# Layer A moved ahead of layer C in each half, every middle tile split in SBUF and turned by DMA, delta taken through its 16 ranks

## The chip, the cores and the metric

The kernel runs on one core of a Trainium2 chip. The metric is the device time of one execution in microseconds (us): the median over runs of the same program. The profile is of one such execution; its span runs from the first to the last instruction, and the device time is a little longer than the span.

The engines are named as in the profile: PE (TensorE, matmuls; PEld is its weight loads), DVE (VectorE), ACT (ScalarE), POOL (GpSimd), SP (SyncE, which here only issues transfers). Each runs its own instructions in the order in which the program has them, and waits at semaphores for the others.

## The reference

Two sequences of 2048 tokens, 256 channels, pass through three residual layers in float32:

```python
x = x + 0.5 * ffn(layernorm(x), w_gate, w_up, w_down)     # layer A
x = x + ssm(layernorm(x), ...)                            # layer B
x = x + 0.5 * ffn(layernorm(x), w_gate, w_up, w_down)     # layer C, the same weights

ffn(x):  h = silu(x @ wg.T) * (x @ wu.T);  return h @ wd.T          # 256 -> 768 -> 256
ssm(x):  x_in, z = split(x @ in_proj.T)                             # 256 -> 2 x 512
         xc = causal depthwise conv (4 taps) of x_in, plus bias
         dt_r, Bm, _ = split(xc @ x_proj.T, [16, 144])              # 16 ranks, 128 states
         delta = clip(softplus(dt_r @ dt_proj.T + dt_b), 0.001, 0.1)
         A_bar = exp(delta * A);  B_bar = (A_bar - 1) / A * Bm
         h[t] = A_bar[t] * h[t-1] + B_bar[t]                        # scan over the tokens
         y = (h @ C_proj.T + xc * D) * silu(z);  return y @ out_proj.T
```

## The kernel before, in words

The work goes in tiles of 512 tokens: four tiles for each of the two sequences, taken in turn. The program is a row of "halves", numbered h. In half h, layer B works on one tile, layer C on the tile whose layer B ran one half earlier, and layer A on the tile whose layer B comes one half later. So a middle half (h = 1 to 6) holds one tile's worth of each of A, B and C. What runs ahead of half 1 is written out in the table `FIRST` (weights are loaded, cast and turned there too), what runs after half 6 in `FINAL`; these tables, and `ORDER` for the middle halves, give PE's order. The orders of DVE, ACT and POOL are written out by hand in a function `half` for each engine.

Names in the tables: ix0 to ix3 and iz0 to iz3 are the eight 128-row pieces of in_proj (6 matmuls of 512 columns each: high and low halves of the 16-bit split times high and low weights), gate0 to up5 the twelve pieces of a feed-forward layer (4 matmuls each), xp0 and xp1 the two products out of x_proj (12 matmuls each: xp0 gives delta before the softplus with x_proj and dt_proj multiplied together beforehand, xp1 gives Bm), cp0 to cp3 the float32 products with C_proj, down00 to down11 and out00 to out11 the products onto tokens. A name is followed by its layer.

- Each of these products but the ones onto tokens takes the next of four PSUM banks, `q`; it waits until the reader of the product four earlier has read its bank. The products onto tokens use two banks `dp`.
- Layernorm: DVE takes statistics, POOL the inverse root (`root`, L420), DVE the normalised tile `xn` (`normalize`, L911), a single buffer for all three layers.
- For B and C, PE then turns `xn` (8 float32 transposes, L1484, into two PSUM banks `tp`), ACT reads the high 16-bit half off them (`xh`, L578) and DVE the low half (`xl`, L920). For A the split is made in SBUF, before turning: ACT writes the high half of `xs` (L586), DVE the low half (L930), and two DMA transposes bring them to `xt` (L392).
- Feed-forward: ACT the silu `sg`, DVE `h` (L943), ACT its high half `hh` (L604), POOL its low half `hl` (L432).
- Convolution: ACT `xc` and `xi`, DVE the other three taps (L968), ACT the high half `xch` (L629), POOL the low half `xcl` (L439).
- Delta: DVE adds the bias (`sp`, L982), ACT exp and log, DVE `dl`, `da`, a series `ser`, the products `sp` and `bb`, the scan `hs` (L1025). DVE `yu` (L1039) and POOL (L447) make the input of out_proj.
- Residuals on DVE: L954.

Of the kernel before, what the change touches and what calls it, by code (L numbers as in the profile page):

```python
# [36 lines left out]
TAPS = 4  # L37
EPS = 1e-5
# [23 lines left out]
ORDER = (("iz0", "B"), ("ix0", "B"), ("ix1", "B"), ("ix2", "B"), ("turn0", "C"), ("iz1", "B"), ("turn1", "C"),  # L62
# [28 lines left out]

FINAL = (("iz0", "B", 7), ("ix0", "B", 7), ("ix1", "B", 7), ("ix2", "B", 7), ("turn0", "C", 7),
# [59 lines left out]
class Half:  # L152
# [41 lines left out]
def macaron(nc, x, in_w, conv_w, conv_b, xp_w, dt_w, dt_b, a_log, d_skip, c_w, out_w, wg, wu, wd, out):  # L194
    with ExitStack() as ctx:
# [6 lines left out]
        def sem(name):  # L202
# [19 lines left out]
        XT = sb("xt", [P, 2, NB, KD, P], F16)  # L222
# [14 lines left out]
                          for name, w in (("st", [6]), ("mv", [2]), ("ve", []), ("rs", [])))  # L237
        NEGH = sb("negh", [P, NB])
# [10 lines left out]
        WXH = [sb(f"wxh{n}", [P, IC, N], F16) for n in range(2)]  # L249
        WXL = [sb(f"wxl{n}", [P, IC, N], F16) for n in range(2)]  # L250
# [51 lines left out]
        NTS = SZ[0][:, 3, :]  # L302
# [24 lines left out]
        dtt_ready = sem("dtt_ready")  # L327
        small = sem("small")
# [5 lines left out]
                                                  for name in ("st_ready", "mv_ready", "ve_ready", "rs_ready"))  # L334
        negh_ready = sem("negh_ready")
# [12 lines left out]
        sz_ready, yu_half, yu_ready = sem("sz_ready"), sem("yu_half"), sem("yu_ready")  # L348
        pc_ready, ep_ready, sp_ready = sem("pc_ready"), sem("ep_ready"), sem("sp_ready")
# [1365 lines left out]
```

## Time and profile before

| what | value |
|---|---|
| times of three runs | 528.2, 530.04, 530.41 us; median 530.04 us |
| the profiled execution | 528.34 us, span 526.5 us |
| PE busy | 495.4 us, 94% of the span |
| DVE, ACT, POOL busy | 415.4, 279.3, 235.7 us |
| granted clock, mean | 0.987 of 2.4 GHz |
| ahead of half 1, halves 1 to 6, after them | 94.8, 354.1, 77.6 us |

The first line of a stretch in a view says how long an engine was busy in it; the chain of waits says which of them the end hung on. Matmuls overlap, so a matmul's own duration is longer than its share of the time.

### The profile page before, as it was taken

How to read it: one execution, taken by the hardware profiler on the slowest of the kernel's cores; microseconds unless marked ns; L12 is line 12 of the kernel's file. 1: busy time of each engine (PE TensorE's matmuls, PEld its weight loads, DVE VectorE, ACT ScalarE, POOL GpSimd, SP SyncE). 2: the span in 40 equal slices, each digit the busy share in tenths (PEclk: the TensorE clock that was granted, in tenths of full speed). 3: DMA queues.
4: the chain of work that ended last, by engine and by line, in shares of the span. 5: the costliest groups of instructions: out<-in, count | busy, mean ns of one | idle time of the engine just before them, and what ended most of it. 6: DMA issues, size and time to landing. Idle time of an engine off the chain costs nothing.

```text
span 526.5 us, 7720 instructions
## 1 busy us (share of the span) xinstructions
PE 495.4 (94%) x2657; PEld 292.6 (56%) x2657; DVE 415.4 (79%) x841; ACT 279.3 (53%) x472; POOL 235.7 (45%) x216
## 2 busy tenths in 40 slices
PE   2789988999999999999999999999999999999686
PEld 2346436646584457646574556646584557645444
DVE  4888996897879977997879877997879877787442
ACT  5384871477408671577408671577408671575032
POOL 1232237164733737163733735163733737163422
PEclk9898999999999999999999999999999999999979
DMA  8401000002020022003020112002020011000001
GB/s 294 130 0 43 2 0 2 0 2 42 21 61 2 9 34 81 1 1 42 23 60 1 20 23 81 1 2 41 24 60 1 18 26 42 1 1 21 20 1 42
DMA packets 27240, 16.84 MB, mean 32 GB/s; under 512 B 15264, under 2 KB 26528, under 8 KB 27184
## 3 DMA queue, kind: packets, MB, share of 16 engines
q1 hardware_dynamic: 26368, 15.26, 11.3%
q8 instruction: 40, 0.66, 0.5%
q10 hardware_dynamic: 816, 0.79, 0.5%
q14 instruction: 16, 0.13, 0.1%
HBM read 8.71 MB, written 4.19 MB: 24 GB/s over the span
## 4 chain that ended last, share of the span: by engine, by line
PE 81%; DVE 10%; ACT 3%; issue 3%; DMA 1%; POOL 1%; POOLq 0%; SPq 0%; ACTq 0%; DVEq 0%
PE q L1579 53%; PE dp L1579 25%; PE tp L1484 3%; DVE xc L968 1%; DMA hh<-in_L_ffn_w_gate_dram 1%; DVE h L943 1%; DVE xn L911 1%; POOL hl L432 1%; DVE hs L1025 1%; ACT xc L572 1%; DVE x L954 1%; DVE st_A L883 1%; DVE wmx L1063 0%; ACT sg L596 0%; DVE xl L920 0%
## 5 line engine op out<-in xcount | busy, mean ns | idle before, releaser
L432 POOL TENSOR_TENSOR hl<-h,hh 128x512 f16<-128x512 f32 x96 | 122.3, 1288 | 102.1 <-ACT hh L604 101.4
L943 DVE SCALAR_TENSOR_TENSOR h<-sg,hsm,q 128x512 f32<-128x512 f32 x96 | 70.5, 741 | 33.6 <-PE q L1579 21.4
L968 DVE SCALAR_TENSOR_TENSOR xc<-xi,cw,xc 128x512 f32<-128x512 f32 x96 | 87.1, 922 | 5.0 <-ACT xi L622 4.5
L578 ACT ACTIVATE xh<-tp 128x512 f16<-128x512 f32 x36 | 19.9, 609 | 113.2 <-PE tp L1484 113.2
L596 ACT ACTIVATE sg<-q 128x512 f32<-128x512 f32 x96 | 56.7, 591 | 36.7 <-PE q L1579 36.7
L604 ACT ACTIVATE hh<-h 128x512 f16<-128x512 f32 x96 | 60.1, 628 | 28.5 <-DVE h L943 28.2
L439 POOL TENSOR_TENSOR xcl<-xc,xch 128x512 f16<-128x512 f32 x32 | 40.6, 1278 | 51.7 <-ACT xch L629 51.7
L1579 PE MATMUL dp<-wo,yu 128*128 128x256 f32 x256 | 58.5, 380 | 1.5 <-POOL yu L447 1.5
L1579 PE MATMUL dp<-wd,hl 128*128 128x256 bf16 x384 | 53.4, 275 | 1.7 <-POOL hl L432 1.7
L1579 PE MATMUL dp<-wd,hh 128*128 128x256 bf16 x384 | 53.5, 276 | 0.9 <-ACT hh L604 0.9
L1579 PEld LDWEIGHTS dp<-wo,yu 128*128 128x128 f32 x256 | 47.2, 190 | 9.0 <-POOL yu L447 2.7
L1579 PEld LDWEIGHTS dp<-wd,hh 128*128 128x128 f16 x384 | 37.9, 99 | 12.9 <-issue 4.6
L447 POOL TENSOR_TENSOR yu<-yu,sz 128x512 f32<-128x512 f32 x32 | 39.6, 1268 | 8.8 <-DVE yu L1039 8.6
L1579 PEld LDWEIGHTS dp<-wd,hl 128*128 128x128 f16 x384 | 37.8, 99 | 7.1 <-issue 2.6
L1579 PE MATMUL q<-xh,wg 128*128 128x512 f16 x120 | 37.0, 391 | 3.8 <-DVE xl L920 3.1
L614 ACT ACTIVATE xc<-q,cb,rw 128x512 f32<-128x512 f32 x32 | 24.9, 779 | 28.9 <-PE q L1579 28.8
L1579 PE MATMUL q<-xl,wih 128*128 128x512 f16 x128 | 38.2, 379 | 0.0
L1579 PE MATMUL q<-xh,wih 128*128 128x512 f16 x128 | 38.1, 379 | 0.0
L1579 PE MATMUL q<-xh,wil 128*128 128x512 f16 x128 | 38.1, 379 | 0.0
L1579 PE MATMUL q<-xl,wg 128*128 128x512 f16 x120 | 37.2, 391 | 0.0
L1579 PE MATMUL q<-xt,wu 128*128 128x512 f16 x144 | 37.0, 379 | 0.0
L1579 PE MATMUL q<-xt,wg 128*128 128x512 f16 x144 | 37.0, 379 | 0.0
(169 smaller groups left out, 845.1 us busy)
## 6 DMA issues: line engine op xcount, KB each, us to landing
xpre<-in_L_attn_x_dram SPq DMA_DIRECT2D x8, 512.0 KB, 4.6
out_dram<-x SPq DMA_DIRECT2D x16, 256.0 KB, 2.1
xc<-in_L_attn_in_proj_w_dram SPq DMA_DIRECT2D x1, 1024.0 KB, 11.2
hl<-in_L_ffn_w_up_dram ACTq DMA_DIRECT2D x3, 256.0 KB, 6.3
hh<-in_L_ffn_w_gate_dram SPq DMA_DIRECT2D x3, 256.0 KB, 6.9
hh<-in_L_ffn_w_down_dram SPq DMA_DIRECT2D x1, 768.0 KB, 8.5
yu<-n_L_attn_out_proj_w_dram SPq DMA_DIRECT2D x1, 512.0 KB, 3.8
yu<-in_L_attn_x_proj_w_dram SPq DMA_DIRECT2D x1, 256.0 KB, 11.4
```

The costliest lines, as they stand in the source:

```text
L432: pool.tensor_tensor(HL[g.f][:, c, :], H[:, j, :], HH[g.f][:, c, :], ALU.subtract)\
L439: pool.tensor_tensor(XCL[:, m, :], XC[g.b][:, m, :], XCH[:, m, :], ALU.subtract)\
L447: pool.tensor_tensor(YU[g.b][:, m, :], YU[g.b][:, m, :], SZ[g.b][:, m, :], ALU.mult)\
L572: act.activation(NIS[:, c, :], NI[:, c, :], ACT.Copy, scale=RSC[:, c:c + 1]).then_inc(in_scaled, 1)
L578: act.activation(XH[g.f][:, kc, :], tp[kc][:, :], ACT.Copy, scale=XS).then_inc(t_hi[kc], 1)
L596: act.activation(SG[:, (first + c) % 2, :], q[bank][:, :], ACT.Silu, scale=QUANT / XS)\
L604: act.activation(HH[g.f][:, c, :], H[:, (first + c) % 3, :], ACT.Copy).then_inc(hh_ready, 1)
L614: act.activation(XC[g.b][:, m, :], q[bank][:, :], ACT.Identity, bias=CB[:, m:m + 1], scale=RW3[:, m:m + 1]).then_inc(xc_begun, 1)
L943: dve.scalar_tensor_tensor(out=H[:, first % 3, :], in0=SG[:, first % 2, :], scalar=HSM[:, c:c + 1], in1=q[bank][:, :], op0=ALU.mult, op1=A ...
L968: dve.scalar_tensor_tensor(out=XC[s][:, m, :], in0=XI[s][:, m, k:k + TILE], scalar=CW[:, m, k:k + 1], in1=XC[s][:, m, :], op0=ALU.mult, op ...
L1484: return pe.transpose(dst, src, IDN[:, :] if ident is None else ident)
L1579: ins = pe.matmul(out, w, a, start=(at == 0), stop=(at == len(terms) - 1))
```

## The change

What it does, part by part:

1. In halves 1 to 6 all three layers' tiles are split in SBUF and turned by DMA, each to an own `xt`; PE's transposes are left at the start and for the last two C tiles alone.
2. ACT normalises A and B's tiles (scale and bias from POOL: `root_tile`, `normalize_act`); C's stay on DVE.
3. In the middle halves A's feed-forward comes ahead of C's, and all of B's in_proj ahead of both.
4. Delta: x_proj's 16 rows are multiplied first, as 32 columns (16 high, 16 low) for each of the four 128-row parts of xc, written to four groups of 32 partitions of one bank (`rank_proj`); ACT copies them to `ser` (`rank_in`), and one float32 product with dt_proj, repeated eight times over the 128 partitions, gives delta before the softplus (`dt_proj`, xd0). The beforehand product of the two weights (dt0) goes; the repeats are loaded by 16 transfers in place of 2.
5. X has four tiles, and residuals are added in place; the separate `xpre` goes, and so does the wait of A's residual for a stored tile.
6. The last half: xp0, xp1, xd0 come after gate1/up1 of C in place of after up5, down comes after cp0 to cp3; two of the four products with silu(z) go to DVE, in groups of half a tile. The last tile's layer C runs in two token halves of 256, from the transposes to the products onto tokens.

```diff
+ORDER = (("ix0", "B"), ("ix1", "B"), ("iz0", "B"), ("ix2", "B"), ("iz1", "B"), ("ix3", "B"), ("iz2", "B"),
...
+def by_dma(part, h):
+    return {"A": h > 0, "Bnext": h > 0, "C": h < LAST - 1}[part]
...
-        X = [sb(f"x{s}", [P, NB, D]) for s in S2]
-        XPRE = [sb(f"xpre{s}", [P, NB, D]) for s in S2]
+        X = [sb(f"x{n}", [P, NB, D]) for n in range(4)]
+        XT = {k: sb(f"xt_{k}", [P, 2, NB, KD, P], F16) for k in ("A", "Bnext", "C")}
...
-            sp.dma_start(XPD, xp_w[0:RANK, :]).then_inc(ld["dt"], 16)
-            sp.dma_start(DTN[:, :], dt_w).then_inc(ld["dt"], 16)
+            for j in range(COPIES):
+                sp.dma_start(XPD[RANK * j:RANK * (j + 1), :], xp_w[0:RANK, :]).then_inc(ld["dt"], 16)
+                sp.dma_start(DTN[:, RANK * j:RANK * (j + 1)], dt_w).then_inc(ld["dt"], 16)
...
+            for h in range(1, LAST - 1):
+                g, ahead = Half(h), Half(h + 1)
+                if ahead.has("A"):
+                    load(ahead)
+                turn(g, "C")
+                turn(g, "Bnext")
+                store(g)
+                if ahead.has("A"):
+                    turn(ahead, "A")
...
+            def root_tile(g, k):
+
+                pool.wait_ge(ve_ready[k], 2 * g.turn(k) + 2)
+                pool.wait_ge(xn_ready, 2 * g.number("norm", k, 1, 1))
+                pool.tensor_tensor(RS[k][:, :], VE[k][:, :], NEGH[:, :], ALU.pow).then_inc(rs_ready[k], 2)
+                pool.wait_ge(rs_ready[k], 2 * g.turn(k) + 2)
+                pool.tensor_tensor(MB[k][:, :], RS[k][:, :], MN[k][:, :], ALU.mult).then_inc(mb_ready[k], 1)
...
+                for b in blocks:
+                    ins = act.activation(XN[:, b, :], X[g.x(k)][:, b, :], ACT.Identity, bias=MB[k][:, b:b + 1],
+                                         scale=RS[k][:, b:b + 1])
...
+            def rank_proj(g):
+
+                who, count = g.before("xp0")
+                pe.wait_ge(readers[who], count)
+                bank = g.bank("xp0")[0]
+                for low in range(2):
+                    for m in range(IC):
+                        pe.wait_ge((xch_ready, xcl_ready)[low], IC * g.index() + m + 1)
+                        ins = pe.matmul(q[bank][2 * RANK * m:2 * RANK * (m + 1), :], WR[:, m, :],
+                                        (XCL if low else XCH)[:, m, :], start=low == 0, stop=low == 1)
+                ins.then_inc(q_full[bank], 1)
+
+            def dt_proj(g):
+                if g.h == 0:
+                    pe.wait_ge(wdt_ready, 1)
+                pe.wait_ge(rk_ready, g.index(1))
+                product(g, "xd0", "B", [(WDT[:, :], RK[:, :])])
...
+            def gate_up_half(g, what):
+                up, half, c = what[0] == "u", int(what[-2]), int(what[-1])
...
+                n = g.number("turn", "C", 1)
+                product(g, what, "C", terms((w1, XH), (w1, XL)), terms((w2, XH), (w3, XH), (w2, XL)),
+                        waits={} if c or up else {0: (t_hi[half], n), KD: (t_lo[half], n)}, tokens=TILE // 2)
```

Below, rows of the built program's order, without what a branch on the weights' range would add. First PE where delta is made, in a middle half. Before, behind C's last `up` (`q` a bank, `wxh` and `wxl` the high and low weights of both products):

```order
L1579 MATMUL q<-xl,wu 128x512
L1579 MATMUL q<-xch,wxh 128x512
L1579 MATMUL q<-xch,wxl 128x512
L1579 MATMUL q<-xcl,wxh 128x512
L1579 MATMUL q<-xch,wxh 128x512
```

Now, behind A's last `up` (`wr` the 32 columns of the ranks, `wdt` the repeated dt_proj, `ser` the copied ranks):

```order
L1739 MATMUL q<-xt_A,wu 128x512
L1794 MATMUL q<-xch,wr 32x512 x4
L1794 MATMUL q<-xcl,wr 32x512 x4
L1739 MATMUL q<-xch,wxh 128x512
...
L1739 MATMUL q<-xcl,wxh 128x512
L1739 MATMUL q<-ser,wdt 128x512
L1739 MATMUL dp<-wd,hh 128x256 x6
L1739 MATMUL dp<-wd,hl 128x256 x5
```

The eight products that need `xcl`'s last part stand directly behind the last `up`, where before its turn came as the twelfth matmul; the float32 product with `ser` stands between xp1 and A's down.

Second, DVE at the end of a half. Before, from `yu` on (A's residual, B's statistics, B's normalising on DVE):

```order
L1039 SCALAR_TENSOR_TENSOR yu<-xc,ds,q 128x512 x4
L954 SCALAR_TENSOR_TENSOR x<-dp,x 128x512
L954 SCALAR_TENSOR_TENSOR x<-dp,xpre 128x512
L883 BN_STATS st_Bnext<-x 128x6
L954 SCALAR_TENSOR_TENSOR x<-dp,xpre 128x512
L883 BN_STATS st_Bnext<-x 128x6 x3
L892 BN_AGGR mv_Bnext<-st_Bnext 128x2 x2
L896 TENSOR_SCALAR ve_Bnext<-mv_Bnext 128x2
L892 BN_AGGR mv_Bnext<-st_Bnext 128x2 x2
L896 TENSOR_SCALAR ve_Bnext<-mv_Bnext 128x2
L911 TENSOR_SCALAR xn<-x,mv_Bnext,rs_Bnext 128x256 x4
L954 SCALAR_TENSOR_TENSOR x<-dp,x 128x512
```

Now (`xs` first B's low half in two parts, then A's in two):

```order
L1201 SCALAR_TENSOR_TENSOR yu<-xc,ds,q 128x512 x3
L1088 SCALAR_TENSOR_TENSOR xs<-xn,xs 128x512
L1109 SCALAR_TENSOR_TENSOR x<-dp,x 128x512
L1201 SCALAR_TENSOR_TENSOR yu<-xc,ds,q 128x512
L1031 BN_AGGR mv_A<-st_A 128x2 x4
L1034 TENSOR_SCALAR mn_A<-mv_A 128x4
L1035 TENSOR_SCALAR ve_A<-mv_A 128x4
L1109 SCALAR_TENSOR_TENSOR x<-dp,x 128x512
L1194 COPY carry<-hs 128x1
L1088 SCALAR_TENSOR_TENSOR xs<-xn,xs 128x512
L1109 SCALAR_TENSOR_TENSOR x<-dp,x 128x512
```

The two residuals that read `dp` around the second `xs` are C's second and B's first: the second part of B's low half now stands behind C's last residual.

Third, ACT at the end of a half, now (before, only the two `xh` of B stood behind the last `hh`):

```order
L716 ACTIVATE sg<-q 128x512 x2
L724 ACTIVATE hh<-h 128x512 x2
L671 ACTIVATE xn<-x,mb_Bnext,rs_Bnext 128x256 x2
L724 ACTIVATE hh<-h 128x512
L671 ACTIVATE xn<-x,mb_Bnext,rs_Bnext 128x256 x2
L706 ACTIVATE xs<-xn 128x512 x2
L671 ACTIVATE xn<-x,mb_A,rs_A 128x256 x4
L706 ACTIVATE xs<-xn 128x512 x2
L734 ACTIVATE xc<-q,cb,rw 128x512
```

B's tile is normalised and its high half split among C's last `hh`, A's behind it, ahead of the next half's `xc`.

## Rows read from the trace of the kernel before

**Rows 1.** Page, busy time of the engines, and chain that ended last.

```profile
PE 495.4 (94%) x2657; PEld 292.6 (56%) x2657; DVE 415.4 (79%) x841; ACT 279.3 (53%) x472; POOL 235.7 (45%) x216
PE 81%; DVE 10%; ACT 3%; issue 3%; DMA 1%; POOL 1%; POOLq 0%; SPq 0%; ACTq 0%; DVEq 0%
```

**Rows 2.** Busy time by stretch: us, each engine, granted clock, DMA share, GB/s.

```profile
0.00:94.83 94.83, 76.00 (x403) 44.90 (x404) 75.77 (x200) 51.29 (x94) 32.26 (x36) 0.96 0.21 65
94.83:448.93 354.10, 353.53 (x1923) 210.18 (x1921) 295.11 (x562) 195.53 (x324) 176.47 (x156) 1.00 0.12 27
212.50:271.33 58.83, 58.83 (x322) 35.03 (x321) 49.15 (x95) 32.57 (x54) 29.55 (x26) 1.00 0.14 28
212.50:238.10 25.60, 25.60 (x128) 13.20 (x127) 23.40 (x50) 17.98 (x32) 11.71 (x11) 1.00 0.00 1
448.93:526.50 77.57, 65.90 (x336) 37.57 (x334) 44.50 (x82) 32.49 (x54) 27.02 (x24) 0.96 0.04 15
503.58:507.08 3.50, 3.46 (x9) 1.02 (x9) 1.18 (x2) 0.94 (x2) 0.00 (x0) 0.51 0.02 5
```

**Rows 3.** Chain of waits through one middle half: start, us, what.

```profile
212.50 0.87 PE tp L1484 x8
213.37 1.73 PE dp L1579 x8
...
222.45 19.42 PE q L1579 x90
241.87 5.24 PE dp L1579 x48
247.11 13.79 PE q L1579 x56
260.91 10.42 PE dp L1579 x72
```

**Rows 4.** DVE groups by form: busy, mean ns of one, idle before.

```profile
L968 DVE SCALAR_TENSOR_TENSOR xc<-xi,cw,xc 128x512 f32<-128x512 f32 x96 | 87.1, 922 | 5.0 <-ACT xi L622 4.5
L920 DVE SCALAR_TENSOR_TENSOR xl<-tp,xh 128x512 f16<-128x512 f32 x36 | 23.1, 684 | 4.9 <-ACT xh L578 4.4
```

**Rows 5.** Instructions on the tile xs: duration ns min/median/max.

```profile
L930 DVE SCALAR_TENSOR_TENSOR xs<-xn,xs x12: 673/1158/1646, 122.9 to 420.4; 128x512 f16<-128x512 f32 x12
DMA to landing us min/median/max: 3.1/3.5/4.9
```

**Rows 6.** Timeline of a middle half: start, us, instruction, idle before.

```profile
238.14 3.49 POOL L432 TENSOR_TENSOR hl<-h,hh 128x512 f16<-128x512 f32 x3
240.54 1.64 DVE L930 SCALAR_TENSOR_TENSOR xs<-xn,xs 128x512 f16<-128x512 f32 x1
242.10 0.74 DVE L982 TENSOR_SCALAR sp<-q,dtb 128x512 f32<-128x512 f32 x1
255.49 1.27 DVE L1025 TENSOR_TENSOR_SCAN hs<-sp,carry,bb 128x512 f32<-128x512 f32 x1
```

**Rows 7.** An ACT group by form, columns as in rows 4.

```profile
L572 ACT ACTIVATE xc<-xc,rsc 128x256 f32<-128x256 f32 x8 | 3.8, 513 | 1.5 <-DVE riv L1110 1.5
```

**Rows 8.** Timeline ahead of half 1, PE, DVE and SP's issues.

```profile
9.37 0.43 SPq L372 DMA_DIRECT2D dl<-in_L_attn_x_proj_w_dram  x1
38.55 1.25 PE L1515 MATMUL q<-dl,da 16*128 16x512 f32 x2 [0.21 <-DVE wil L1150]
69.30 0.39 PE L1579 MATMUL q<-xcl,wxh 128*128 128x512 f16 x1 [0.63 <-POOL xcl L439]
70.50 0.75 DVE L982 TENSOR_SCALAR sp<-q,dtb 128x512 f32<-128x512 f32 x1
```

**Rows 9.** Chain of waits at the end: start, us, what.

```profile
476.60 0.73 ACT sp L643
483.23 1.25 DVE hs L1025
491.58 5.89 PE dp L1579 x26
```

More of the change, by code:

```diff
@@ L113, in plan @@
 def plan():
-    number, reader, count = {}, {}, dict.fromkeys(("norm", "turn", "split", "ffn", "token", "ring", "w_dve", "w_act"), 0)
+    number, reader, count = {}, {}, dict.fromkeys(("turn", "ffn", "token", "ring", "w_dve", "w_act"), 0)
     def take(family, part, h, n=1):
@@ L133, in plan @@
             reader[take("ring", part, h)] = (last, count[last])
+        elif what[:-2] in ("gate", "up"):
+            if what == "gate00":
+                take("ffn", part, h)
+            reader[take("ring", what + part, h)] = ("h" if what[0] == "u" else "sg",
+                                                    HC * number["ffn", part, h] + HC * int(what[-2]) + int(what[-1]) + 1)
         elif what[:-1] in ("gate", "up"):
@@ L142, in plan @@
         elif what[:-1] == "xp":
-            reader[take("ring", what + part, h)] = ("pc", h + 1) if what == "xp0" else ("bm", h + 1)
+            reader[take("ring", what + part, h)] = ("rk", h + 1) if what == "xp0" else ("bm", h + 1)
+        elif what[:-1] == "xd":
+            reader[take("ring", what + part, h)] = ("pc", h + 1)
         elif what[:-1] in ("ix", "iz", "cp"):
@@ L402, in _, with load, turn @@
-            for h in range(1, LAST + 1):
-                half(Half(h))
+            def load(g):
+                if g.h > 2:
+                    sp.wait_ge(st_y[g.f], 32 * g.tile("A") - 32)
+                sp.dma_start(X[g.x("A")][:, :, :], xrows(g.f, g.tile("A"))).then_inc(ld_x[g.f], 16)
+            def turn(g, k):
+                if k == "A" and g.h > 1:
+                    sp.wait_ge(h_ready, HC * g.number("ffn", "A", back=1) + HC)
+                for n, split in enumerate((s_hi, s_lo)):
+                    sp.wait_ge(split, 2 * g.number("split", k) + 2)
+                    sp.dma_start_transpose(XT[k][:, n, :, :, :].rearrange("p b k t -> p (b k) t"),
+                                           XS16[:, n, :, :].rearrange("p b d -> p (b d)")).then_inc(turned[n], 16)
@@ new lines, in store @@
+            def store(g):
+                for j in range(2):
+                    blocks = slice(2 * j, 2 * j + 2)
+                    sp.wait_ge(res_done, 2 * g.number("token", "C") + j + 1)
+                    sp.dma_start(orows(g.f, g.tile("C"))[:, blocks, :], X[g.x("C")][:, blocks, :])\
+                        .then_inc(st_y[g.f], 16)
+            load(Half(1))
+            turn(Half(1), "A")
+            for h in range(1, LAST - 1):
[7 more added lines that the diff above has]
+                    turn(ahead, "A")
@@ L738, in _ @@
+                normalize_act(g, "Bnext", (0, 1))
+                hidden_high(g, "C", (5,))
+                normalize_act(g, "Bnext", (2, 3))
+                split_hi(g, "Bnext", (0, 1))
+                if ahead.has("A"):
+                    normalize_act(ahead, "A", (0, 1, 2, 3))
+                    split_hi(ahead, "A", (0, 1))
+            first = Half(1)
             before, start, late, last = Half(-1), Half(0), Half(LAST - 1), Half(LAST)
@@ L978, in delta_in @@
             def delta_in(g):
-                bank, uses = g.bank("xp0")
+                bank, uses = g.bank("xd0")
                 dve.wait_ge(q_full[bank], uses)
@@ new lines, in half @@
+                hidden(g, "A", (0,))
+                conv(g, 3, (2,))
+                hidden(g, "A", (1,))
+                conv(g, 3, (1,))
+                hidden(g, "A", (2,))
+                conv(g, 3, (0,))
+                hidden(g, "A", (3, 4))
+                halo(g)
+                hidden(g, "A", (5,))
+                if ahead.has("A"):
+                    stats(ahead, "A", (0, 1, 2, 3))
+                delta_in(g)
+                delta(g)
+                series(g, (0, 1))
+                residual(g, "A", 0)
@@ new lines, in half @@
+                split_lo(g, "Bnext", (0,))
+                residual(g, "C", 0)
+                skip_y(g, (3,))
+                if ahead.has("A"):
+                    variance_tile(ahead, "A")
+                residual(g, "C", 1)
+                carry(g)
+                split_lo(g, "Bnext", (1,))
+                residual(g, "B", 0)
+                stats(Half(g.h + 1), "C", (0, 1))
+                variance(Half(g.h + 1), "C", (0,))
+                if ahead.has("A"):
+                    split_lo(ahead, "A", (0, 1))
@@ L1346, in _ @@
+            first = Half(1)
             before, start, late, last = Half(-1), Half(0), Half(LAST - 1), Half(LAST)
@@ L1417, in _ @@
             scan(start)
-            halo(start)
             hidden(start, "A", (4, 5))
@@ L1580, in accumulate, with product @@
                 return ins
-            def product(g, what, part, terms, more=(), waits={}):
+            def product(g, what, part, terms, more=(), waits={}, tokens=TILE):
                 who, count = g.before(what, part)
@@ L1587, in product @@
                 bank = g.bank(what, part)[0]
-                accumulate(q[bank][:, :], terms, more, flags[0], waits).then_inc(q_full[bank], 1)
+                accumulate(q[bank][:, 0:tokens], terms, more, flags[0], waits).then_inc(q_full[bank], 1)
             def gate_up(g, k, what):
@@ L1673, in do @@
                     in_proj(g, what)
-                elif what[:-1] == "xp":
-                    x_proj(g, int(what[-1]))
+                elif what == "xp0":
+                    rank_proj(g)
+                elif what == "xp1":
+                    b_proj(g)
+                elif what == "xd0":
+                    dt_proj(g)
                 elif what[:-1] == "cp":
```

817 lines of the change are left out of this document (432 added, 385 removed), and 56 rows, old and new, of tables (FINAL, FIRST, ORDER).

## The prediction

> **What bounds the kernel now.** I read the page first: PE is busy 94% of the span, and the chain that ended last runs through PE for 81% of it [rows 1]. Then the busy times by stretch, because a share over the span mixes stretches. In halves 1 to 6 PE is busy 353.53 of 354.10 us at full clock, and in an undisturbed half all 58.83 of 58.83, while DVE has 49.15, ACT 32.57 and POOL 29.55 [rows 2]. So there PE's work is the time, and a us taken from it is a us saved until something else is late. Ahead of half 1 PE is idle for 18.8 of 94.83 us, and after half 6 for 11.7 of 77.57 [rows 2]: those stretches hang on chains through DVE and ACT. The chain through one half [rows 3] gives PE's prices: eight transposes 0.87 us; 90 matmuls of 512 columns 19.42, so 0.2158 each; a feed-forward's products onto tokens 5.24.
>
> **Middle halves, PE's work.** Per half, 58.83 us:
> - The transposes of B and C go, two blocks of 0.87: -1.74.
> - xp0's 12 matmuls go, 12 x 0.2158: -2.59.
> - The float32 product xd0 is added. It has the form of a cp; 13.79 us hold 48 matmuls and four cp's [rows 3], so one costs (13.79 - 48 x 0.2158) / 4 = 0.86: +0.86.
> - rank_proj's eight matmuls are added, 512 columns each, in four groups of 32 columns. No row of before shows such a group. If four run side by side it is 2 x 0.2158 = 0.43, if one after another 8 x 0.2158 = 1.73. Below nothing it can't be, for the columns must pass.
>
> Together 55.36 and rank_proj's 0.43 to 1.73: a half of 55.8 to 57.1. The Trainium skill, "TensorEngine Tiling (Array Packing)", Key Properties, says that different tiles run weight loads and matmuls in parallel, but that a change of the tiling mode drains the engine; by the first the half is 55.8, by the second somewhat more, twice a half, and no run here shows either yet.
>
> **Middle halves, waits.** What the removed work leaves bare has to be looked for, half by half from the start of ix0 (t = 0), with row prices.
>
> Rank_proj's second four need the last `xcl`. PE comes to them at 10.36 + 10.36 + 0.2 = 20.9 (48 matmuls of in_proj, 48 of A). DVE's convolution can start at about 3.0 and has to fit twelve taps, four `xn`, two low halves and three `h` ahead of the last tap. The low halves are the point: `xl` from PSUM took 684 ns [rows 4], the same split from SBUF took 673 to 1646, median 1158 [rows 5], the 1.64 one while POOL was subtracting [rows 6]. So each of the new SBUF splits in this part of the half costs 0 to 1.0 more than `xl`, and takes turns with POOL. The Trainium skill, "SBUF — State Buffer", Who interferes with whom, states the reason: a DVE instruction with two SBUF inputs contends with a GpSimd instruction that reads SBUF, one with a single SBUF input doesn't; the trace agrees (1.64 against 0.67 us). I lay the taps out with one POOL operation of 3.49 / 3 = 1.16 [rows 6] in the way of every third: the last tap ends at 19.5, ACT's `xch` at 20.1, and POOL, with an `hl` ahead of it, has `xcl` at 21.8. That is a wait of 0.9 if the eight run in 0.43, and none if they take 1.73. So rank_proj and this wait hide each other: 1.3 to 1.7 in all. Behind it ACT has a table load and two `hh` ahead of the copy to `ser`; xd0 comes 2.59 after rank_proj and may wait up to 0.4. cp0 needs the bank that the fourth `h` of C frees behind the scan: 0 to 0.5. Against that stands that any of my engine times may be early by as much. I take 1.5 for rank_proj and all waits: a half of 56.86. Bounds: 0.43 with no wait (55.8), and 1.73 with 1.5 of waits (58.6).
>
> What is costed at nothing:
> - ACT's added work, eight `xn` at 0.513 [rows 7], the copy and two high splits more, some 5 us on 32.57: ACT stays under 38 of 57.
> - Six DMA transposes in place of two a half. C's tile has the in_proj and A's layer as cover. The tightest is B's low half: it stands behind C's last residual, 0.70 + 0.14 + 0.67 to 1.65, and lands 3.1 to 4.9 later [rows 5], 4.6 to 7.4 us in all; out_proj (10.42 + 1.73 - 5.24 = 6.91 [rows 3]) and the four high matmuls of ix0 (0.86) cover 7.8. If it came later, each us would count. SP has nothing ahead of it: the stores and A's turns stand behind.
> - The scan chain now has A's down and eleven of C's products as cover (see the rivals).
>
> Six halves: 6 x 56.86 = 341.2 for 354.1: **-13.0** (-19.3 to -2.5).
>
> **Ahead of half 1.** The product dt0 goes: 1.25 on the chain [rows 8]. But delta now takes two steps: from the end of the last xcl matmul to `sp` it was 70.50 - 69.52 = 1.0; now the copy, up3, gate4 and xp1 (20 x 0.2158 = 4.3) and xd0 (0.86) come between, 5.2. With 1.25 and a shorter low part of the weights won, and the halo copy (some 1.0) and the wait for `bm` moved out of the way, I get +0.8; A's statistics ahead of B's `xl` and turn1 behind out11 delay half 1's start by another 1; a better order of `hh` wins about as much: **+1** (-2 to +3). The 14 added loads occupy SP's queue for 14 x 0.43 = 6.0 [rows 8]; the small constants behind them then land in the low 20s; their first reader is the bound on the convolution, at about 31 in the timeline, and C_proj and out_proj, some us later, are turned at about 49: hidden. Were the cover gone, DVE's chain would start up to 6 later.
>
> **After half 6.** The last token tile: out_proj ended at 497.5, the span at 526.5: 29.0 us [rows 9]. In token halves, C's first transposes wait for statistics of half the tile only once and for half of `xh` and `xl`: gates start 1.4 earlier; the first half's down runs inside the second half's gates, and the last `hl` is half as long: 1.4 more. Together -2.8. At their start I leave PE's clock at 0.51 (the 1.2 GHz level) as in the row, PE having had nothing to do since out_proj but transposes [rows 2]. Half 7 pays: xp0 moved up to four products stands at 14.7 us, where the last `xcl` comes at 18 to 19 (same taps, nearly the same DVE order), so PE waits 3 to 4; from `sp` to the scan's end it took 484.5 - 476.6 = 7.9 [rows 9] and two `h` now lie in it, so the scan ends at 32 to 34, against 33.0 before; but behind it stand part of a product, cp, down (5.24) and out (6.91), where before down was done in the gap. I get out_proj's end 2 to 4.7 later, and take +2.8: **0** in all (-3 to +3).
>
> **The sum.** 526.5 - 13.0 + 1 + 0 = 514.5; the profiled execution's time is 1.84 above its span, so 516.3, **516 us**. That execution (528.34) lies 1.7 under the median of the three runs (530.04); I leave the sum at its own base, inside the range's slack. About 0.5% is what a measurement of this kernel can tell from no change: 527.4 to 532.7.
>
> **Rivals.**
> 1. *No waits.* The four column groups run side by side and no wait shows: a half of 55.8, -19.3, the ends as above: 510; with the ends at -2 and -2, 505. For it: six halves before held 0.57 us of waits together [rows 2]. Against: SBUF splits and POOL's turns in the first 22 us. Chance 0.22.
> 2. *DVE and POOL set the first part of the half.* The port rule taken to its end: all twelve taps and both splits alternate with POOL's operations, five of them (5 x 1.16 = 5.8) ahead of the last tap rather than the half that I took, so `xcl` comes 2.9 later, and rank_proj waits for it, 24.7 + 0.1 - 20.9 = 3.9 in place of 1.5: 59.2 a half, 526.5 + 1 + 1 + 1.8 = 530, no change. For it: the 1.64 [rows 6], and a tap's mean of 0.92 [rows 4], well over the 0.68 of `xl`, which has the same size. Against: before, DVE got through 23.40 us of such work in the first 25.60 of a half [rows 2], and the part is now some 21. Chance 0.13.
> 3. *Slower: the scan is late.* From xd0's end to cp0 PE has 5.24 + 11 x 4 x 0.2158 = 14.7 us. In the half before, the same chain took from 242.10 to 256.76, 14.7 [rows 6]: the cover would just do, and what exceeds it is a wait of PE, each half. It decides at 2.2 us more, when it eats the 59.02 - 56.86 won; at 4 us more a half is 60.9: 526.5 + 11 + 1 + 1.8 = 540. For it: residuals, statistics and three `h` lie between the steps on DVE. Against: 7.9 us when nothing lies between [rows 9], and C's `h` then wait for PE, not DVE for itself. Chance 0.07.
>
> **Chances and range.** The forecast has 0.55, by its own terms 511 to 522; rivals 0.22, 0.13, 0.07; 0.03 for what I don't see. Range 505 to 528: it takes in the forecast, most of rival 1 and the near part of rival 2. Faster by over 0.5%: 0.55 + 0.22 + 0.05 of rival 2 + 0.01 = 0.83; within 0.5%: 0.07 of rival 2 + 0.01 = 0.08; slower: 0.01 + 0.07 + 0.01 = 0.09.
>
> **What would show it.** Right: halves of 56 to 57.5 us with PE busy all but about a us, no transposes in them; the eight rank matmuls in under a us or behind an `xcl`; B's low transposes landing before ix0's fifth matmul; half 7's PE idle at rank_proj, and the last tile under 27 us. Wrong: PE waiting at cp0 for the scan, at ix0 for a transpose, or at rank_proj for over 2 us; a granted clock under 1.00 in the middle halves, which would price all of PE's work anew.

## The result, and the profile after

The changed kernel takes 528.18 us (median of 20 runs, 526.77 to 529.04) where the kernel before, on the same chip, takes 530.18 (20 runs): a ratio of 0.9967, 95% interval 0.9955 to 0.9978. 516 was forecast, with a range of 505 to 528. The profiled execution took 528.05 with a span of 526.3, against 526.5 before.

The page of the changed kernel, busy times and the chain that ended last (before: [rows 1]):

```profile
PE 484.6 (92%) x2591; PEld 281.9 (54%) x2591; DVE 386.3 (73%) x799; ACT 309.2 (59%) x540; POOL 240.5 (46%) x220
PE 80%; DVE 7%; ACT 6%; issue 3%; POOL 2%; DMA 1%; SPq 0%; DVEq 0%; ACTq 0%
```

PE has 10.8 us less to do and the span is 0.2 shorter, so PE stands idle for about 10.6 us more than before. Where? The chain of waits cuts the span at the first product of half 1 (ix0), of half 7, and at the residual behind out_proj. Before, these stood at 94.83 + 0.87 + 1.73 = 97.43, at 448.93 + 2.60 = 451.53 [rows 2, 3], and out_proj ended at 491.58 + 5.89 = 497.47 [rows 9].

| stretch | before | after | difference | forecast |
|---|---|---|---|---|
| ahead of half 1 | 97.43 | 105.34 | +7.91 | +1 |
| halves 1 to 6 | 354.10 | 341.56 | -12.54 | -13.0 |
| half 7, to the end of out_proj | 45.94 | 52.90 | +6.96 | +2.8 |
| the last tile | 29.03 | 26.50 | -2.53 | -2.8 |
| span | 526.5 | 526.3 | -0.2 | -12 |

The middle and the last tile came as forecast; both ends gave back all of it. One middle half in the chain of waits of the changed kernel (before: [rows 3]):

```profile
164.80 20.72 PE q L1739 x96
185.52 0.55 PE q L1794 x8
186.07 3.56 PE q L1739 x14
189.62 5.24 PE dp L1739 x48
194.86 9.50 PE q L1739 x44
...
204.49 4.59 PE q L1739 x12
209.07 12.15 PE dp L1739 x80
```

No transposes, no engine but PE, and the eight rank products (L1794) in 0.55 us. The next half starts at 221.22, and halves 2 to 6 all last 56.42. Busy time by stretch of the changed kernel, columns as in [rows 2]; the first two and the last rows are the ends:

```profile
69.40:75.40 6.00, 6.00 (x22) 2.48 (x22) 0.00 (x0) 0.60 (x1) 1.85 (x2) 0.72 0.00 0
78.00:86.00 8.00, 3.97 (x11) 1.31 (x12) 6.65 (x9) 6.10 (x11) 1.92 (x2) 0.64 0.00 0
...
164.80:221.22 56.42, 56.29 (x304) 32.41 (x302) 44.02 (x86) 37.03 (x63) 30.33 (x26) 1.00 0.22 48
446.90:499.80 52.90, 45.88 (x215) 24.69 (x212) 33.51 (x55) 24.47 (x39) 16.86 (x14) 0.94 0.03 11
```

At the ends PE waits, and its granted clock then lies below 1.00 (0.72 and 0.64), that is, for part of the time at the 1.2 GHz level. Timeline of the changed kernel ahead of half 1, PE's rows first, then ACT's:

```profile
69.06 0.39 PE L1794 MATMUL q<-xcl,wr 128*32 128x512 f16 x1 [0.72 <-POOL xcl L514]
...
75.40 1.02 PE L1739 MATMUL q<-ser,wdt 128*128 128x512 f32 x2
...
83.06 1.03 PE L1739 MATMUL q<-xt_C,wih 128*128 128x512 f16 x2 [4.03 <-ACT sg L716]
...
69.49 0.60 ACT L764 ACTIVATE ser<-q 128x512 f32<-128x512 f32 x1 [1.95 <-PE q L1794]
75.66 0.69 ACT L788 ACTIVATE bm<-q,ia 128x512 f32<-128x512 f32 x1 [5.57 <-PE q L1739]
76.36 1.28 ACT L916 ACT_TABLE_LOAD   x1
77.66 0.63 ACT L768 ACTIVATE sp<-sp 128x512 f32<-128x512 f32 x1
...
82.43 1.05 ACT L716 ACTIVATE sg<-q 128x512 f32<-128x512 f32 x2
```

And DVE's adding of the bias, the step between xd0 and the softplus:

```profile
76.53 0.75 DVE L1137 TENSOR_SCALAR sp<-q,dtb 128x512 f32<-128x512 f32 x1 [7.41 <-PE q L1739]
```

The copy of the ranks (`ser`) is done at 70.1, but xd0 (`wdt`) starts at 75.40: up3, gate4 and xp1 stand between on PE. ACT meanwhile stands at `bm`, which needs xp1; behind `bm` comes the table load, and only then the softplus's exponential, at 77.66. Before, the load ran while ACT had nothing else to do, and the exponential came at 71.34; the same rows of the kernel before:

```profile
68.60 1.28 ACT L808 ACT_TABLE_LOAD   x1
...
71.34 0.72 ACT L643 ACTIVATE sp<-sp,xri 128x512 f32<-128x512 f32 x1 [1.46 <-DVE sp L982]
...
76.27 0.57 ACT L596 ACTIVATE sg<-q 128x512 f32<-128x512 f32 x1
```

So the softplus is 6.3 late, and `sg` of gate4, behind a second load, 82.43 - 76.27 = 6.2; PE's iz3 waits for the bank that this `sg` reads. Half 7 has the same order. The chain of waits of the changed kernel there:

```profile
462.76 1.29 DVE xc L1123
...
464.08 0.64 ACT xch L749
...
464.78 1.17 POOL xcl L514
...
466.00 0.61 PE q L1794
466.60 4.09 PE q L1739 x12
...
470.71 0.69 ACT bm L788
...
471.42 1.28 ACT L955
...
472.71 0.64 ACT sp L768
...
479.89 7.72 PE q L1739 x20
```

PE waits for the last `xcl`, goes through the 12 matmuls of xp1 in 4.09 instead of 2.59, and ACT's `bm` and table load stand on the chain again, ahead of the softplus.

### The profile page after: what moved, and what is told of

Its sections match the earlier page's. It is cut to its first block, busy times and chain, and to the rows that moved or that the text cites. A ratio compares the mean times of both kernels' runs of the same rounds, so it can differ in the third digit from the quotient of the medians.

```text
span 526.3 us, 7715 instructions
## 1 busy us (share of the span) xinstructions
PE 484.6 (92%) x2591; PEld 281.9 (54%) x2591; DVE 386.3 (73%) x799; ACT 309.2 (59%) x540; POOL 240.5 (46%) x220
## 4 chain that ended last, share of the span: by engine, by line
PE 80%; DVE 7%; ACT 6%; issue 3%; POOL 2%; DMA 1%; SPq 0%; DVEq 0%; ACTq 0%
PE q L1739 54%; PE dp L1739 24%; POOL xcl L514 1%; DMA hh<-in_L_ffn_w_gate_dram 1%; DVE xc L1123 1%; PE tp L1633 1%; PE q L1794 1%; DVE x L1109 1%; DVE h L1101 1%; DVE xn L1048 1%; PE q L1633 1%; ACT xc L653 1%; ACT sg L716 0%; DVE wmx L1225 0%; DVE rmx L1266 0%
## 5 line engine op out<-in xcount | busy, mean ns | idle before, releaser
L497 POOL TENSOR_TENSOR hl<-h,hh 128x512 f16<-128x512 f32 x90 | 109.5, 1231 | 108.9 <-ACT hh L724 108.5
L1123 DVE SCALAR_TENSOR_TENSOR xc<-xi,cw,xc 128x512 f32<-128x512 f32 x96 | 80.3, 840 | 7.8 <-ACT xi L742 6.9
L1739 PE MATMUL q<-xt_Bnext,wih 128*128 128x512 f16 x224 | 59.3, 379 | 0.8 <-ACT xt_Bnext L659 0.7
L1109 DVE SCALAR_TENSOR_TENSOR x<-dp,x 128x512 f32<-128x512 f32 x48 | 33.0, 687 | 34.6 <-PE dp L1739 34.6
L1739 PE MATMUL q<-xt_C,wg 128*128 128x512 f16 x192 | 51.3, 392 | 6.6 <-ACT sg L716 3.1
L1739 PE MATMUL q<-xt_C,wu 128*128 128x512 f16 x192 | 50.1, 384 | 0.7 <-DVE h L1101 0.7
L477 POOL TENSOR_TENSOR rs_C<-ve_C,negh 128x2 f32<-128x2 f32 x16 | 16.6, 1040 | 66.8 <-DVE ve_C L1023 66.8
L1739 PE MATMUL q<-xt_A,wu 128*128 128x512 f16 x144 | 37.0, 379 | 1.5 <-DVE h L1101 1.5
L1739 PE MATMUL q<-xt_A,wg 128*128 128x512 f16 x144 | 37.0, 379 | 0.3 <-ACT sz L756 0.3
L1088 DVE SCALAR_TENSOR_TENSOR xs<-xn,xs 128x512 f16<-128x512 f32 x36 | 29.0, 817 | 9.9 <-ACT xs L706 9.9
```

What stands on the lines that cost most here:

```text
L477: pool.tensor_tensor(RS[k][:, blocks], VE[k][:, blocks], NEGH[:, blocks], ALU.pow)\
L497: pool.tensor_tensor(HL[g.hid(k)][:, c, :], H[:, j, :], HH[g.hid(k)][:, c, :], ALU.subtract)\
L1088: dve.scalar_tensor_tensor(out=XS16[:, 1, 2 * j:2 * j + 2, :], in0=XN[:, 2 * j:2 * j + 2, :], scalar=XS, in1=XS16[:, 0, 2 * j:2 * j + 2, : ...
L1109: dve.scalar_tensor_tensor(out=x, in0=dp[j][:, :].rearrange("p (b d) -> p b d", d=D), scalar=1.0 if k == "B" else 0.5 * QUANT, in1=x, op0= ...
L1123: dve.scalar_tensor_tensor(out=XC[s][:, m, :], in0=XI[s][:, m, k:k + TILE], scalar=CW[:, m, k:k + 1], in1=XC[s][:, m, :], op0=ALU.mult, op ...
L1739: ins = pe.matmul(out, w, a, start=(at == 0), stop=(at == len(terms) - 1))
```

## The experiments

Theory A: at both ends two things hold the softplus, PE's order (xd0 behind xp1) and ACT's (`bm` and the table load behind xp1), and either alone is enough. The rivals stand in the expectations. All kernels were timed beside the kernel before; "start" is where half 1's ix0 begins, "half" one of halves 2 to 6, in us from each one's profiled execution.

| kernel | start | half 1 | half | half 7 | last tile | span | median | ratio to before, 95% |
|---|---|---|---|---|---|---|---|---|
| changed | 105.34 | 59.46 | 56.42 | 52.90 | 26.5 | 526.3 | 528.18 | 0.9967 (0.9955 to 0.9978) |
| ACT's order | 103.71 | 59.45 | 56.42 | 53.48 | 27.7 | 526.5 | 526.69 | 0.9925 (0.9910 to 0.9941) |
| PE's order | 104.64 | 59.46 | 56.42 | 55.10 | 28.1 | 529.4 | 531.13 | 1.0001 (0.9985 to 1.0018) |
| both orders | 98.73 | 59.45 | 56.42 | 48.43 | 27.9 | 516.6 | 518.67 | 0.9783 (0.9767 to 0.9799) |
| both, again | 98.86 | 59.45 | 56.42 | 48.22 | 28.0 | 516.6 | 518.61 | 0.9771 (0.9744 to 0.9799) |
| ranks serial | 104.44 | 60.94 | 58.01 | 53.14 | 26.5 | 535.1 | 536.85 | 1.0117 (1.0098 to 1.0135) |
| both, no detour | 98.59 | 60.44 | 57.50 | 45.86 | 26.6 | 519.0 | 521.22 | 0.9817 (0.9789 to 0.9845) |
| both, C turned on PE | 98.64 | 59.64 | 57.30 | 49.36 | 26.8 | 520.9 | 523.61 | 0.9871 (0.9847 to 0.9895) |
| both, whole last tile | 98.35 | 59.45 | 56.42 | 49.53 | 29.3 | 518.7 | 519.20 | 0.9785 (0.9758 to 0.9811) |
| the same, again | 99.29 | 59.45 | 56.42 | 48.60 | 28.7 | 518.1 | 519.96 | 0.9790 (0.9764 to 0.9816) |
| both, rank products later | 99.78 | 59.47 | 56.42 | 48.54 | 27.9 | 517.8 | 519.93 | 0.9794 (0.9766 to 0.9822) |
| both, half 1 mended | 99.19 | 58.64 | 56.42 | 48.83 | 27.9 | 516.7 | 518.05 | 0.9753 (0.9727 to 0.9779) |
| both, half 7 as before | 99.79 | 59.46 | 56.42 | 48.50 | 27.9 | 517.7 | 519.61 | 0.9786 (0.9758 to 0.9814) |

"start" differs by up to 1.4 us between kernels whose program is the same up to there; halves 2 to 6 repeat to 0.01.

**ACT's order alone** (the same in half 7):

```diff
+            act.preload_act_table_set("natural_log_exp_and_others")
             rank_in(start)
-            input_in(start)
-            act.preload_act_table_set("natural_log_exp_and_others")
...
             decay_exp(start)
+            input_in(start)
```

> Only ACT's order in the two unrolled half steps (halves 0 and 7) is changed: the table load stands ahead of the rank copy, and the copy of bm behind the decay's exponential, as in the rolled half. Theory A (two things hold the softplus at the ends, either of them alone is enough: on PE xd0 stands behind xp1, on ACT bm and the table load stand behind xp1): the softplus still waits for xd0, so it starts when DVE's sp ends, 77.3 instead of 77.66 at the start and 472.3 instead of 472.71 at the end, and bm then stands ahead of the second table load; 528 +-1, no change that can be measured. Rival B (the late table load, 1.28, and bm, 0.69, are what the ends lost): both ends 2 us shorter, 524. Rival C (it is the lower granted clock after PE's idle time, or the 14 further loads): no change.

The median fell by 1.5, more than theory A said and less than rival B. Half 7 and the last tile got no shorter, against B. The start came 1.6 earlier, but little of that by ACT's order: the table load now lies in a wait, and the exponential still waits for DVE and xd0, as this ACT row shows; the window under it is PE from the last rank product to xd0:

```profile
76.05 0.63 ACT L768 ACTIVATE sp<-sp 128x512 f32<-128x512 f32 x1 [5.54 <-DVE sp L1137]
...
69.40:74.00 4.60, 4.52 (x21) 2.04 (x22) 0.14 (x1) 0.60 (x1) 2.27 (x3) 1.00 0.00 0
```

PE's program there is the same as in the changed kernel and so are its two waits (1.29 and 0.72), but the granted clock stayed at 1.00, where it was 0.72: xd0 came 4.65 after the last rank product instead of 6.34. That is 1.7; the last rank product itself came 0.4 later (69.48 for 69.06), and 0.4 is what the load's new place gives, as theory A said. Together that is the 1.6 of this execution. Its span of 526.5 is the longest of the six runs (down to 523.8); what made the others shorter is not shown.

**PE's order alone:**

```diff
-("xp0", "B", 0), ("up3", "A", 0), ("gate4", "A", 0), ("xp1", "B", 0), ("xd0", "B", 0), ("gate5", "A", 0),
+("xp0", "B", 0), ("up3", "A", 0), ("xd0", "B", 0), ("gate4", "A", 0), ("xp1", "B", 0), ("gate5", "A", 0),
...
-("xp0", "B", 7), ("xp1", "B", 7), ("xd0", "B", 7),
+("xp0", "B", 7), ("xd0", "B", 7), ("xp1", "B", 7),
```

> Only TensorE's order in the two unrolled half steps is changed: xd0 directly behind up3 (half 0) and directly behind xp0 (half 7), ahead of xp1; ACT's order stays, bm and the table load ahead of the softplus. Theory A: the softplus now waits for xp1, which comes one product later than before, so nothing is gained and up to 0.7 us at each end may be lost: 528 to 530. Rival D (only the place of xd0 on PE matters): 5 us less at the start and 3 less at the end, 520. Rival C: no change.

Nothing is gained, as theory A has it, and rival D falls. The loss is larger than theory A's: 531.13 is 1.1 above its range, and half 7 is 2.2 longer than in the changed kernel: `bm` now stands behind xd0 as well and comes 2.4 later in it. ACT's rows ahead of half 1: DVE had its `sp` by 72.7, but the exponential still waits for `bm` and the load:

```profile
75.41 0.69 ACT L788 ACTIVATE bm<-q,ia 128x512 f32<-128x512 f32 x1 [4.75 <-PE q L1739]
76.11 1.28 ACT L916 ACT_TABLE_LOAD   x1
77.41 0.63 ACT L768 ACTIVATE sp<-sp 128x512 f32<-128x512 f32 x1
```

**Both together,** the two diffs above in one kernel:

> Both orders changed together in halves 0 and 7. Theory A: the softplus starts at 72 to 72.5 instead of 77.66 at the start and at 468.3 to 468.8 instead of 472.71 at the end, and what hangs on it (the scan, gate4's sg, the C products) comes as much earlier, less what other work then ends last: 5 us at the start, 3 to 4 us at the end, 518 to 521. Rival B: no more than the ACT order alone gives. Rival C: no change or 1 to 2 us.

And once more, beside later kernels on another chip:

> The kernel with both orders mended once more, beside the next three on one chip: 518 to 519.5, 0.978 of the kernel before.

518.67 and 518.61, as theory A has it: 9.5 us less than the changed kernel, where one order alone gave 1.5 and the other cost 3. The timeline of the first, PE then ACT:

```profile
70.79 1.02 PE L1739 MATMUL q<-ser,wdt 128*128 128x512 f32 x2
...
78.68 1.90 PE L1739 MATMUL q<-xt_Bnext,wu 128*128 128x512 f16 x8 [1.26 <-ACT sg L716]
...
98.73 0.79 PE L1739 MATMUL q<-xt_Bnext,wih 128*128 128x512 f16 x2 [0.67 <-ACT xt_Bnext L659]
...
72.71 0.63 ACT L768 ACTIVATE sp<-sp 128x512 f32<-128x512 f32 x1 [2.09 <-DVE sp L1137]
...
78.06 1.05 ACT L716 ACTIVATE sg<-q 128x512 f32<-128x512 f32 x2
```

The exponential comes at 72.71, PE's wait for `sg` shrinks from 4.03 to 1.26, and half 1 starts at 98.73: +1.3 on before. Half 7 is 48.43: +2.5. All 14 added loads are still there, so the 9.5 was not theirs; what they cost by themselves isn't shown, as the 1.3 is the sum of gains and costs.

**Rank products in one column tile:**

```diff
-ins = pe.matmul(q[bank][2 * RANK * m:2 * RANK * (m + 1), :], WR[:, m, :],
-                (XCL if low else XCH)[:, m, :], start=low == 0, stop=low == 1)
+ins = pe.matmul(q[bank][0:2 * RANK, :], WR[:, m, :],
+                (XCL if low else XCH)[:, m, :], start=low + m == 0, stop=low * m == IC - 1)
...
```

> The eight rank products all go to the first 32 columns of the array, one accumulation group, instead of four column tiles (the copy of the result and the product with the delta weights use 32 rows instead of 128; the same values are computed). Theory A (TensorE alone sets the half, the four column tiles run side by side, so 8 products cost 0.55 us): one after the other they cost 8 x 0.216 = 1.73, each of the six rolled halves becomes 1.2 us longer, 57.6 instead of 56.42, and the time 535 to 537. Rival E (something else than TensorE ends last in the half, or the products would have run one after the other anyway): the halves stay at 56.4, 528 +-1.

536.85. Chain of waits of a middle half:

```profile
223.38 20.72 PE q L1739 x96
244.10 1.83 PE q L1794 x8
...
281.39 18.78 PE q L1739 x87
```

1.83 for 0.55, and the half, 281.39 - 223.38 = 58.01, grows by 1.59: the 1.28, and 0.3 more in the products behind, of which xd0 has 32 rows here. So PE alone sets the half, and the four column tiles do run side by side. By the Trainium skill, "TensorEngine Tiling (Array Packing)", Key Properties, products in different tiles run in parallel; the trace agrees (0.55 against 1.83).

**Without the detour,** on the kernel with both orders:

```diff
-rank_proj(g)
+product(g, "xp0", "B", [(w[:, m, :], part[:, m, :]) for m in range(IC)
+                        for w, part in ((WXH, XCH), (WXL, XCH), (WXH, XCL))], waits=...)
...
```

> On the kernel with both orders mended (518.7), delta without its detour through the ranks: xp0 is again 12 products of 128x512 and softplus reads it directly; no rank products, no rank copy, no xd0. The 12 products use the weights of xp1 in place of delta's own, so delta's values are others, its instructions the same as in the kernel before. Theory A: TensorE sets the half, so a rolled half goes from 56.42 to 56.42 + 2.59 - 0.55 - 0.87 = 57.6 and six of them cost 7 us; at the ends the softplus starts 0 to 1 us earlier or later; 524 to 527. Rival F (the detour itself, not where it stood, is what made the ends longer, and the rolled halves gained by the transposes alone): the ends become 2 to 4 us shorter and the halves no longer, 515 to 518.

521.22, between the two. The rolled half is 57.50 (57.6 expected), chain of waits:

```profile
216.53 25.90 PE q L1736 x120
...
274.04 25.90 PE q L1736 x120
```

But half 7 is 45.86, 2.6 shorter than with the detour, which is before's 45.94. So the detour is worth 1.1 in each rolled half and costs 2.6 in half 7 even in the mended order, while nothing of it shows at the start (98.59 for 98.73); both A and F are half right.

**Layer C turned by PE,** on the same kernel: the split for C goes back to ACT's `norm_hi` and DVE's `norm_lo`, and its two DMA transposes go:

```diff
-("iz3", "B"), ("gate0", "A"), ("up0", "A"), ("gate1", "A"),
+("iz3", "B"), ("turn0", "C"), ("gate0", "A"), ("up0", "A"), ("turn1", "C"), ("gate1", "A"),
...
-                split_hi(g, "C", (0, 1))
+                norm_hi(g, "C", (0, 1))
...
```

> On the kernel with both orders mended (518.7), layer C of halves 1 to 6 is turned by TensorE again (16 transposes a half, the two evictions by ACT and the two low parts by DVE in place of the two splits each), behind iz3 and up0. Theory A: each rolled half 16 x 0.109 = 1.74 us longer, six of them 10.4: 529, as long as their results come in time. Rival E: the turned tile was never on the path that sets the half, 518 to 520.

523.61. The expectation counted 16 transposes; layer C has 8, one block of 0.87 [rows 3], and the half grows by just that, 57.30 - 56.42 = 0.88. Six halves of it on 518.67 make 523.9, so theory A holds with the count put right, and rival E falls. From one half's start to the next:

```profile
215.58 10.36 PE q L1740 x48
...
272.88 10.36 PE q L1740 x48
```

**The last tile whole,** on the same kernel, in the orders of the kernel before; it was run twice:

```diff
-("turn0", "C", 8), ("gate00", "C", 8), ("up00", "C", 8), ("gate01", "C", 8), ("up01", "C", 8), ("gate02", "C", 8),
+("turn0", "C", 8), ("turn1", "C", 8), ("gate0", "C", 8), ("up0", "C", 8), ("gate1", "C", 8), ("up1", "C", 8),
...
```

> On the kernel with both orders mended (518.7), the last tile of layer C goes through whole again, in the order of the kernel before, not in token halves. Theory A: the stretch behind the last product of out goes from 26.5 us back to 29.0, and nothing else moves: 521 (520.4 to 521.8). Rival (the tail costs the same either way, and its 2.5 us came from an earlier start of the last tile): 518.7.

> The whole last tile once more, on the same chip as the kernel that it is compared with: its profiled span was 2.1 us longer, its median only 0.5. Theory A (the token halves are worth 2.5 us): 520.4 to 521.8. Rival H (in most runs TensorE goes through the halves at the lower clock, after its idle time behind out, which takes 1 to 2 us of it back): 518.7 to 520.

519.20 beside 518.67 for the token halves, then 519.96 beside 518.61: 0.5 and 1.35 more, not 2.5. The intervals of each pair overlap, so a gain by the token halves is likely and not shown. The profiles say why it is less: in the changed kernel the 30 gate and up matmuls behind the first transposes took 4.58, in the kernel with both orders 5.72, at a lower granted clock; windows of that stretch, the changed kernel first:

```profile
505.00:510.00 5.00, 5.00 (x38) 4.15 (x37) 1.92 (x4) 2.80 (x8) 1.80 (x3) 0.81 0.01 3
```

```profile
494.00:499.60 5.60, 5.60 (x32) 4.16 (x32) 1.44 (x3) 2.21 (x7) 1.34 (x2) 0.60 0.01 3
```

That agrees with rival H; why the clock differs behind like waits isn't shown.

**Rank products later in half 7:**

```diff
-("gate1", "C", 7), ("up1", "C", 7), ("xp0", "B", 7), ("xd0", "B", 7), ("xp1", "B", 7), ("gate2", "C", 7), ("up2", "C", 7),
+("gate1", "C", 7), ("up1", "C", 7), ("gate2", "C", 7), ("up2", "C", 7), ("xp0", "B", 7), ("xd0", "B", 7), ("xp1", "B", 7),
...
```

> On the kernel with both orders mended (518.7), in half 7 gate2 and up2 stand ahead of the rank products, which TensorE had waited for some 3.6 us in three pieces, and the table load stands ahead of the last copy to xch, in ACT's idle 1.29. Theory A (that idle time is on the path, and two more products, 1.73, fill half of it; the table load no longer holds the rank copy, 0.6): 1.5 to 2.5 us less, 516.2 to 517.2. Rival G (the wait is only moved behind the softplus, since TensorE then runs out of products two sooner, with the four banks full): 518 to 519.

**Half 7 as before,** all gates first and the downs ahead of the C products, and ACT and DVE in the order that goes with it:

```diff
-("up5", "C", 7), ("cp0", "B", 7), ("cp1", "B", 7), ("cp2", "B", 7), ("cp3", "B", 7), ("down00", "C", 7),
+("up5", "C", 7), ("xp1", "B", 7), ("xp0", "B", 7), ("xd0", "B", 7), ("down00", "C", 7), ("down01", "C", 7),
...
```

> On the kernel with both orders mended, half 7 goes back to the placing of the kernel before: all six gates and ups ahead of the products with xc, the four downs behind these and ahead of the four C products (xp1, xp0, xd0 in this order, so that the last wait for xcl lies in xp1). Theory A (half 7 is set by what TensorE has to do beside the softplus and the scan; the downs, 5.2 us, cover more of that chain than the gates, which stop when the four banks are full): 48.4 becomes 46 to 47.2, the time 516 to 517.5. Rival (the later softplus costs as much as the better cover gives): 518 to 520.

519.93 and 519.61, so theory A falls in both: half 7 stays at 48.54 and 48.50. The second time is within its rival's range, the first 0.9 above rival G's; the spans are 1.1 to 1.2 us longer, most of it in their starts (1.05 and 0.93). The wait moves to the scan, `hs`, for which PE had not waited in half 7 of the kernel with both orders. PE's first C product in the one and in the other:

```profile
473.94 3.77 PE L1741 MATMUL q<-hs,wc 128*128 128x512 f32 x8 [0.60 <-DVE hs L1181]
```

```profile
477.10 3.70 PE L1742 MATMUL q<-hs,wc 128*128 128x512 f32 x8 [3.42 <-DVE hs L1183]
```

**Half 1,** on the kernel with both orders:

```diff
             norm_lo(start, "Bnext", (1,))
-            split_lo(first, "A", (0, 1))
...
                 stats(g, "C", (2, 3))
+                if g.h == 1:
+                    variance(g, "C", (1,))
+                    split_lo(g, "A", (0, 1))
...
```

> On the kernel with both orders mended, DVE's two low splits of the first layer A that is turned by DMA stand behind the residual and the statistics of half 1, not ahead of them; they waited 0.74 and 0.95 for ACT's high splits, and half 1 lasts 59.5 where later halves last 56.42. Theory A (half 1 is long because DVE enters it late): 1 to 2 us less, 516.8 to 517.8. Rival (the first gate then waits as much longer for its turned tile, or ACT holds half 1): 518.3 to 519.2.

518.05 beside 518.61, within the intervals and between theory A's range and the rival's; half 1 went from 59.45 to 58.64. PE's waits in it, in the kernel with both orders and in this one:

```profile
111.87 1.04 PE L1739 MATMUL q<-xt_A,wg 128*128 128x512 f16 x4 [0.34 <-ACT sz L756]
...
116.17 1.04 PE L1739 MATMUL q<-xt_A,wu 128*128 128x512 f16 x4 [1.53 <-DVE h L1101]
```

```profile
115.81 1.04 PE L1743 MATMUL q<-xt_A,wu 128*128 128x512 f16 x4 [1.23 <-DVE h L1101]
```

So DVE's late entry explains 0.8 of the 3 us by which half 1 is longer. Of the rest, 1.23 is the wait for `h` that is left; why that `h` is late, and what remains, stays open.

## Why the prediction was wrong

- **PE bounds the middle halves: right.** Forecast 56.86, measured 56.42. Of that 55.36 was PE's known work; rank products and all waits were taken as 1.5 and came to 1.06. The rank products took 0.55 (0.43 to 1.73 forecast), and xd0 0.86 from its start at 188.60 to that of the next product at 189.46, as forecast. Only half 1 gained nothing (59.46 for 58.83).
- **Rival 1, no waits: near.** Its half was 55.8.
- **Rival 2, DVE and POOL set the first part: did not come.** The rank products stand in the chain without a wait, and the 36 low splits in SBUF had a median of 688 ns against 1158 [rows 5]; that 1158 lies between six splits at 0.67 us and six at 1.64 and is the time of none. By the Trainium skill, "SBUF — State Buffer", Who interferes with whom, a DVE instruction with two SBUF inputs contends with a GpSimd instruction that reads SBUF. The trace agrees: six of the 36 took up to 1477 ns, each beside POOL's `yu`, and the others 0.67 to 0.69 us.
- **Rival 3, the scan is late: did not come.** PE waited 0.13 at cp0, not more.
- **Ahead of half 1, +1 forecast, +7.9 measured: the step that failed.** The text had the detour, "5.2" between the last xcl matmul and `sp` for 1.0 before, and then set 3.4 of gains against it ("I get +0.8"), the wait for `bm` among them. These gains did not reach the chain. The convolution's first tap came at 56.29, in the kernel before at 55.82, and the last rank product started at 69.06, where the last xcl matmul of the kernel before started at 69.30 [rows 8]. DVE's taps, in the kernel before and in the changed one:

```profile
55.82 5.22 DVE L968 SCALAR_TENSOR_TENSOR xc<-xi,cw,xc 128x512 f32<-128x512 f32 x7
...
56.29 5.22 DVE L1123 SCALAR_TENSOR_TENSOR xc<-xi,cw,xc 128x512 f32<-128x512 f32 x7
```

From the start of that product to `sp` it then took 76.53 - 69.06 = 7.5, for 70.50 - 69.30 = 1.2 before. Of this 1.7 is PE's lower clock: in the kernel with ACT's order alone, at a clock of 1.00, it took 5.8. And ACT's order was not priced at all: `bm` and the table load, 1.97, stand behind xp1 and ahead of the softplus, where the forecast had `bm` out of the way. The experiment on both orders shows that these two orders are the cause: with them mended the start is 98.73, +1.3.

- **Half 7, +2.8 forecast, +7.0 measured: the same step.** PE's wait at the rank products was forecast (3 to 4; 2.05 + 0.84 came). What was left out is the order behind it, `bm`, the table load, the wait for `sg` (3.13), and xp1 at the lower clock (+1.5). With both orders half 7 is +2.5.
- **The last tile, -2.8 forecast, -2.5 measured: near, and in part luck.** The forecast left PE's clock at 0.51 there; the -2.5 came with gates at 0.81. With both orders mended, at 0.60, the stretch is 27.9, -1.1, and by the medians the token halves are worth 0.5 to 1.35.
- **No change was given 0.08** through rival 2 and a remainder. It came by another way than rival 2: the ends were taken as terms of 1 and 0 with 3 us to either side, and lay 6.9 and 4.4 off.

With both orders mended the sum holds nearly as it was written: 526.5 + 1.3 - 12.5 + 2.5 - 1.1 = 516.7, the span measured is 516.6, and 514.5 was forecast. That the start then comes near the forecast's +1 is in part luck: the way from the last rank product to `sp` is 71.92 - 69.59 = 2.3 there, not some 5, and the 3.4 of gains don't show there either.

## What to carry to other kernels

When a step becomes two steps on an engine that runs in order, list on every engine what stands between the first and the second, table loads included: each such thing can come onto the chain. A gain further up pays for it only as far as it reaches the operand that both versions wait for; here next to none of 3.4 us did. Two orders that hold the same result hide each other: mending one showed little or a loss, mending both gave 9.5 us. And a gain in a rolled half says nothing of the unrolled ends, which have tables of their own and where PE is not the bound.

## What the runs showed of the hardware

The same PE program with the same two waits (1.29 and 0.72 us) went on at a granted clock of 0.72 in one kernel and of 1.00 in another, 1.7 us apart over the same 21 matmuls from the last rank product to xd0; after the out products the last tile's gates came at 0.81 or 0.60. So where PE has stood idle its products can't be priced to better than that spread. Eight products of 32 columns took 0.55 us in four column tiles and 1.83 in one.
